# Four graph layers: target rows made by TensorE, a narrower layer-0 table, and degree roots gathered from a table of their own

## What was changed

The row of targets is made by TensorE: it transposes a target column that is broadcast to 128 columns, into PSUM (bank 7 alone in the combined passes, so one buffer), where DVE reads it. The target rows' table, its loads and its SBUF ring go. `layer0_sums` has 128 columns. The degree roots of all nodes are stored as a table of two columns, and the sources' roots are gathered from it by GpSimd during `p0`. `e0` scatters straight from the messages. The sums leave out the products with k > j within a group, and have one PSUM bank in place of two.

```diff
-        Z0 = dram("layer0_sums", (NP + TRASH, DZ))
+        Z0 = dram("layer0_sums", (NP + TRASH, D))
+        CT = dram("degree_roots", (NP, 2))
...
         def sums_of(q):
-            return ps[:, 6 + q % 2, 0:KD]
+            return ps[:, 6, 0:KD]
+        def key_row(phase, b):
+            bank = dict(e0=2 + b % 2, flags=2 + b % 2, e4=2).get(phase, 7)
+            return ps[:, bank, 0:K * P]
...
-            def key_rows(phase, i, b, s):
-                base = KEYS[phase] * NG
-                wait(sp, same_in, base if known(b) and b < UE else base + b - UE + 1)
-                sp.dma_start(krow[:, s, :], KTb[i][b].unsqueeze(0).to_broadcast([P, K * P])).then_inc(key_in[s], 16)
...
             steps(sp, NG, 0, source_rows, UE)
+            sp.wait_ge(roots_by_node, 2)
+            sp.dma_start(CT[0:NB * B, :].rearrange("(b p g) i -> p b (g i)", p=P, g=G),
+                         ctn[:, :].rearrange("p (b e) -> p b e", b=NB)).then_inc(roots_out, 16)
             load_steps(lambda b, s: load_x(b, s, xin, x_full, p0["x_T"], True, xin_in))
...
+            def source_roots(t, s, live):
+                rows_in("c", CT[:, :], eidx[:, SRC, :], lambda k: cslot[:, (t * K + k) * 2:(t * K + k + 1) * 2], t, s)
+            pool.wait_ge(roots_out, 16)
+            each(NG, 0, source_roots)
             after_p0(pool)
...
-            def e0_copies(t, s, live):
+            def e0_fills(t, s, live):
                 group_freed(act, scattered, SCATTERS["e0"], t, s)
-                nc.scalar.activation(sca0[:, s, :].rearrange("p (k f) -> p k f", k=K)[:, :, 0:D],
-                                     messages[:, bass.ds(t, 1), :].rearrange("p a (k f) -> p (a k) f", k=K),
-                                     ACT.Copy).then_inc(sca_in, 1)
                 zero_batch(A3b, t)
...
-                for i in range(2):
-                    nc.vector.tensor_copy(z[:, :, D + i], cSD[:, i, bass.ds(t * C, G)])
...
-                nc.vector.tensor_tensor(mat[:, q % M, :, :], krow[:, q, :].unsqueeze(1).to_broadcast([P, 2 * K, K * P]),
+                nc.vector.tensor_tensor(mat[:, q % M, :, :], key_row(phase, b).unsqueeze(1).to_broadcast([P, 2 * K, K * P]),
                                         keys4[:, bass.ds(b * 2 * K, 2 * K)].unsqueeze(2).to_broadcast([P, 2 * K, K * P]),
                                         ALU.is_equal).then_inc(same_in, 1)
...
+            def key_rows(phase, i, b):
+                base = KEYS[phase] * NG
+                wait(pe, same_in, base + b - (1 if phase in ("e0", "flags") else 0))
+                for k in range(K):
+                    mine = key[:, i, b * K + k:b * K + k + 1]
+                    last = nc.tensor.transpose(key_row(phase, b)[:, k * P:(k + 1) * P], mine.to_broadcast([P, P]),
+                                               ident[:, :])
+                last.then_inc(key_in, 1)
...
                 for j in range(K):
-                    for k in range(K):
+                    for k in range(j + 1):
...
                 if live(t - 5):
                     project(w2, t - 5, tT[:, (s - 5) % 2, :], C, W1s, g3(wide(3)), w2["z_out"])
+                    key_rows("w2", DST, t - 5)
```

More of the change, by code:

```diff
@@ L40 @@
 KD = K * D
-DZ = 144
 HB = NB // 2
@@ L79, in build @@
         out_last = out[(NB - 1) * B:N, :].rearrange("(p g) f -> p (g f)", g=G)
-        AF = T * D + 2 * UE * K * DZ
+        AF = T * D + (UE + 2 * M) * KD
         big = sb("big", [P, AF])
@@ L103, in build @@
         ci, ch, trash_i = r[10].bitcast(I32), r[11].bitcast(F16), r[12].bitcast(I32)
-        r = carve(0, T * D, UE * K * DZ, UE * K * DZ)
-        messages, gat0, sca0 = ring(r[0], NG), ring(r[1], UE), ring(r[2], UE)
-        r = carve(0, U * C * DZ, UE * EC, 2 * EC, U * EC, U * KD)
+        r = carve(0, T * D, UE * KD)
+        messages, gat0 = ring(r[0], NG), ring(r[1], UE)
+        r = carve(0, U * EC, UE * EC, 2 * EC, U * EC, U * KD)
         zt, xt, tT, yt, msg2 = ring(r[0], U), ring(r[1], UE), ring(r[2], 2), ring(r[3], U), ring(r[4], U)
@@ L169, in build @@
         cS, cD = cSD[:, 0, :], cSD[:, 1, :]
+        ctn = sb("degree_roots_by_node", [P, NB * G * 2])
+        cslot = sb("degree_roots_of_source", [P, T * 2])
         cDD = sb("recip_deg_dst", [P, NB * C])
@@ L214, in nodes, with slots @@
             return a if half is None else a[:, half * HB:(half + 1) * HB, :]
+        def slots(table):
+            return table.rearrange("p (b c) -> p b c", c=C)[:, :, G:C]
         def known(v):
@@ L259, in build @@
         CONSTS, KEYS_PADDED = range(1, 3)
-        WEIGHTS, KEY_ROWS, ROOTS, BN_ROOT = range(1, 5)
+        WEIGHTS, ROOTS, BN_ROOT = range(1, 4)
         consts_in = sem("consts_in")
@@ L270, in build @@
         targets = sem("scatter_indices_ready")
-        key_in = sems("key_row_in", UE)
+        roots_by_node, roots_out = sem("degree_roots_by_node_ready"), sem("degree_roots_stored")
+        key_in = sem("key_row_in")
         gathered = sems("gathered", UE)
@@ L309, in build @@
         KEYS = dict(e0=0, flags=1, w2=2, w3=3, w4=4, e4=5)
-        GATHERS = dict(x=0, e0=1, w2=2, w3=3, w4=4, e4=5)
+        GATHERS = dict(x=0, c=1, e0=2, w2=3, w3=4, w4=5, e4=6)
         SCATTERS = dict(e0=0, w2=1, w3=2, w4=3, e4=4)
@@ L471, in _ @@
             after_p5(sp)
-            steps(sp, NG, 0, lambda t, s, live: key_rows("e4", DST, t, s), UE)
             after_edges(sp, "e4")
@@ L483, in _ @@
             steps(sp, NB, 3, p6_loads, UL)
-            sp.wait_ge(trash_in, 16 * 9)
+            sp.wait_ge(trash_in, 16 * 5)
             sp.wait_ge(zeros_in, 16 * 3 * NB)
@@ L529, in rows_out @@
                 j = SCATTERS[phase]
-                pool.wait_ge(sca_in, j * NG + t + 1)
+                if phase != "e0":
+                    pool.wait_ge(sca_in, (j - 1) * NG + t + 1)
                 if not known(t) or t >= 2:
@@ L539, in rows_out, with sca_row @@
                         out=table, out_offset=bass.IndirectOffsetOnAxis(ap=sidxt[:, i, e:e + 1], axis=0),
-                        in_=tile(s, k), in_offset=None, compute_op=ALU.add).then_inc(scattered[s], 16)
-            def sca_row(s, k):
+                        in_=tile(t, s, k), in_offset=None, compute_op=ALU.add).then_inc(scattered[s], 16)
+            def sca_row(t, s, k):
                 return sca[:, s, k * D:(k + 1) * D]
@@ L554, in gather0 @@
                 wait(pool, grouped, t - UE + 1)
-                rows_in("e0", Z0[:, :], eidx[:, DST, :], lambda k: gat0[:, s, k * DZ:(k + 1) * DZ], t, s)
+                rows_in("e0", Z0[:, :], eidx[:, DST, :], lambda k: gat0[:, s, k * D:(k + 1) * D], t, s)
             each(NG, 0, gather0)
             all_groups(pool, gathered, GATHERS["e0"])
-            pool.wait_ge(trash_in, 16 * 9)
+            pool.wait_ge(trash_in, 16 * 5)
             pool.wait_ge(targets, 1)
+            pool.wait_ge(msg_in, NG)
             each(NG, 0, lambda t, s, live: rows_out(
-                "e0", Z0[:, :], SRC, lambda s, k: sca0[:, s, k * DZ:(k + 1) * DZ], t, s))
+                "e0", Z0[:, :], SRC, lambda b, s, k: messages[:, b, k * D:(k + 1) * D], t, s))
             def exchange(phase, table_in, tile, free, table_out):
@@ L575, in _ @@
             pool.wait_ge(targets, 2)
[L576 removed]
+            exchange("w2", Z0[:, :], lambda q, k: zt[:, q, (G + k) * D:(G + k + 1) * D], w2["ua"], A1[:, :])
             after_w2(pool)
@@ L621, in _ @@
             nc.scalar.activation(Wls[:, :], ps[:, 6, D:2 * D], ACT.Copy).then_inc(scalar_at, 1)
[L622 to L625, removed]
             def zero_batch(a, b):
@@ L687, in _ @@
             all_groups(act, gathered, GATHERS["e0"])
-            def e0_copies(t, s, live):
+            def e0_fills(t, s, live):
                 group_freed(act, scattered, SCATTERS["e0"], t, s)
-                nc.scalar.activation(sca0[:, s, :].rearrange("p (k f) -> p k f", k=K)[:, :, 0:D],
-                                     messages[:, bass.ds(t, 1), :].rearrange("p a (k f) -> p (a k) f", k=K),
-                                     ACT.Copy).then_inc(sca_in, 1)
                 zero_batch(A3b, t)
-            steps(act, NG, 0, e0_copies, UE)
+            steps(act, NG, 0, e0_fills, UE)
             after_edges(act, "e0")
@@ L975, in _ @@
             dve.wait_ge(vector_at, PREPARED)
+            by_node = ctn[:, :].rearrange("p (b g i) -> p b g i", g=G, i=2)
+            for i, a in enumerate((cS, cD)):
+                nc.vector.tensor_copy(by_node[:, :, :, i], nodes(a)).then_inc(roots_by_node, 1)
             def scatter_indices(i):
@@ L1002, in body @@
                     m = s % M
-                    dve.wait_ge(key_in[s], nth(KEYS[phase], b, s, NG, 16, UE))
+                    dve.wait_ge(key_in, base + b + 1)
+                    krow = key_row(phase, b)
                     if used:
@@ L1008, in body @@
                         last = nc.vector.scalar_tensor_tensor(
-                            out=same[:, m, k, k * P:], in0=krow[:, s, k * P:K * P], scalar=mine,
```

(48 more changed lines are left out.)

23 lines of the change are left out of this document (4 added, 19 removed).

## What the kernel has to compute

```python
x = ln(x + L0(x))   # relu(segment_sum((x W.T + b)[dst] * r[src] * r[dst], src)), r = rsqrt(degree), self-loops included
x = ln(x + L1(x))   # two GCN convolutions with self-loops, relu between
x = ln(x + L2(x))   # GCN, batch norm, leaky relu; deg_out and deg_in roots
x = ln(x + L3(x))   # three relation weights by edge type, mean over edges, linear, norm
```

## The kernel as it stood

| | |
|---|---|
| time, median of 3 | 6253.39 us (6248.8 to 6258.29) |
| the profiled execution | 6255.38 us, its span 6253.6 us |
| PE / DVE / ACT / POOL busy | 62% / 78% / 52% / 64% |
| DMA | 1695.48 MB, mean 271 GB/s; 662839 packets, 88684 of them under 512 B |

### Profiler output for the unedited kernel

One profiled execution on the slowest core, in us unless ns is written; L12 is line 12 of the kernel. 1 busy time (PEld: TensorE's weight loads), 2 busy tenths in 40 slices (PEclk: granted clock), 3 DMA queues, 4 the chain that ended last, 5 costly groups with the idle time before them and its releaser, 6 DMA issues. The chain is left out here.

```text
span 6253.6 us, 87123 instructions
## 1 busy us (share of the span) xinstructions
PE 3905.8 (62%) x25838; PEld 3245.3 (52%) x25838; DVE 4849.1 (78%) x12364; ACT 3255.5 (52%) x7953; POOL 4009.2 (64%) x2562
## 2 busy tenths in 40 slices
PE   7798710077777677745555589788879900255555
PEld 1297610076767677745555489777768700122222
DVE  8797692198887899977787779899967600699999
ACT  0032111198888677756666622389963311355556
POOL 6603768778888688867777754433338688655554
PEclk9899965599999899976666699899999955677777
DMA  7899998799999999989999999799963244544443
GB/s 281 294 418 358 317 250 189 196 365 367 367 356 325 299 332 331 333 270 320 330 335 329 319 347 418 308 342 346 352 236 81 65 35 35 155 175 178 176 175 140
DMA packets 662839, 1695.48 MB, mean 271 GB/s; under 512 B 88684, under 2 KB 316913, under 8 KB 662381
## 3 DMA queue, kind: packets, MB, share of 16 engines
q1 hardware_dynamic: 384890, 1177.83, 51.5%
q0 software_dynamic: 178752, 146.25, 15.4%
q10 hardware_dynamic: 98738, 365.95, 14.5%
HBM read 935.27 MB, written 754.41 MB: 270 GB/s over the span
## 5 line engine op out<-in xcount | busy, mean ns | idle before, releaser
L1392 PE MATMUL ps<-ident,big 128*128 128x128 f32 x6076 | 823.8, 284 | 726.9 <-ACT big L726 425.8
L1392 PEld LDWEIGHTS ps<-ident,big 128*128 128x128 f32 x6076 | 711.2, 147 | 769.2 <-issue 693.8
L1400 PE MATMUL ps<-weight,big 128*128 128x128 f32 x7448 | 980.1, 287 | 16.4 <-ACT big L721 9.0
L1589 PE MATMUL ps<-big,ident 128*128 128x512 f32 x784 | 461.0, 744 | 785.6 <-POOL big L613 393.7
L1400 PEld LDWEIGHTS ps<-weight,big 128*128 128x128 f32 x7448 | 928.6, 202 | 43.9 <-issue 37.9
L1448 PE MATMUL ps<-big,same_target 128*128 128x128 f32 x2352 | 464.3, 330 | 630.0 <-DVE same_target L1059 505.1
L538 POOL DMA_INDIRECT edge_sums<-scatter_rows,scatter_index x392 | 703.0, 1793 | 151.1 <-issue 119.8
L524 POOL DMA_INDIRECT big<-layer_sums,edges_index x392 | 477.4, 1218 | 435.7 <-DMA layer_sums<-big 279.9
L1448 PEld LDWEIGHTS ps<-big,same_target 128*128 128x128 f32 x2352 | 378.3, 229 | 686.9 <-DVE same_target L1059 555.4
L1589 PEld LDWEIGHTS ps<-big,ident 128*128 128x128 f32 x784 | 180.8, 243 | 1065.1 <-issue 1065.0
L653 ACT ACTIVATE big<-ps 128x1024 f32<-128x1024 f32 (+2 forms) x490 | 459.1, 937 | 522.2 <-PE ps L1392 355.4
(11 more groups left out here) (195 smaller groups left out, 10698.0 us busy)
## 6 DMA issues: line engine op xcount, KB each, us to landing
state<-big SPq DMA_DIRECT2D x196, 640.0 KB, 6.0
big<-state SPq DMA_DIRECT2D x196, 512.0 KB, 6.8
big<-edge_sums SPq DMA_DIRECT2D x196, 512.0 KB, 3.5
big<-in_x_dram SPq DMA_DIRECT2D x194, 512.0 KB, 8.8
key_row<-key_rows SPq DMA_DIRECT2D x588, 128.0 KB, 4.4
projected_1a<-big SPq DMA_DIRECT2D x98, 640.0 KB, 7.5
big<-projected_1a SPq DMA_DIRECT2D x98, 640.0 KB, 7.0
projected_1b<-big SPq DMA_DIRECT2D x98, 640.0 KB, 5.7
```

What stands on the lines that cost most here:

```text
L1392: last = nc.tensor.transpose(out[:, g - cols[0], :], a[:, g * D:(g + 1) * D], ident[:, :])
L1400: last = nc.tensor.matmul(out[:, g, :], a[:, g * D:(g + 1) * D], weight[:, :], start=True, stop=True)
L1589: last = nc.tensor.matmul(ps[:, 2 * (q % U) + h, :], ident[:, :], a, start=k == 0, stop=k == 1)
```

## Measured

The edit saved 2.8% of the run time.

The changed kernel took 6082.84 us (median of 4 runs, 6040.9 to 6110.01) against 6255.84 us for the old one on the same chip: ratio 0.9719, 95% interval 0.9651 to 0.9787. The profiled execution is the shortest one, 6040.9 us, span 6038.8. The 70 us between the shortest and the longest run of one kernel need an explanation too.

A forecast was written before the change was run, and what follows sets the result against it. DMA was taken to bound the first node and last passes, DMA and GpSimd the layer-0 pass, DVE layer 1. 6253 + 55 - 60 - 35 = about 6213, set at 6207 us for GpSimd's gathers; 6125 to 6300 in 8 of 10.

The forecast's parts named there:

- +55 in the first node pass: First node pass: narrower table's store adds 30 us, gathers of the degree roots 25 us net; plus 55 us.
- -60 in the layer-0 pass: Layer-0 combined pass, near its DMA and GpSimd limits: 7% fewer bytes, 0.6 us a step, about 60 us in 98 steps.
- -35 in the last combined pass: Last combined pass, at DMA 1.00 and 331 GB/s: loses 12.8 MB of key rows, some 35 us.
- 30 us for the store: First node pass: 12,544 64-byte pieces ahead of its first load, 68 us at 86 ns each, put at 30 us.
- 25 net for the pass: First node pass: 25,088 packets from 196 gathers, 135 us at 86 ns each, put at 25 us net.
- the 17 us saved: Narrower table: 64 bytes less in each of 100,352 rows, 6.4 MB, some 17 us of DMA.
- GpSimd's wait: First node pass: issuing 196 root gathers takes 252 us, fitting GpSimd's 279.9 us wait if it starts soon.
- The layer-1 pass: Layer-1 combined pass: full on DVE, 200 of 200 us, so it keeps its time.
- has room in these stages: Edge passes: TensorE's two extra transposes replace one float32 product dropped by the triangular sums, and TensorE has room.
- The stages "as they are": Relation stage and the two scatters bound by issue: they stay as they are, no gain or loss.
- The other side: First pass: small packets cost full 86 ns, hold up loads, plus 150 us against 95 won, about 6310 us; slower 0.26.

## Review

### Why the prediction was right in direction and wrong in size

The prediction said 6207 us, 6125 to 6300, from +55 in the first node pass, -60 in the layer-0 pass and -35 in the last combined pass. Measured were 6083 us, outside the range and nearly four times the forecast gain (173 us against 46). In the profiles these three stages came out at +6, -87 and -93 us, and layer 0's own gathers and scatters, which were to stay, at -33. The main cause of the measured outcome is that the target rows no longer pass through SyncE's queue. With every part of the change kept, and only an unread 128 KB row load and its wait put back in each step, the kernel took 6231 us, 0.9999 of the old one (0.9983 to 1.0014). Without the TensorE part but with the rest of the change it took 6176 us, against 6100 for the changed kernel and 6242 for the old one on the same chip: 76 us of 141 are the TensorE part even after what it costs, 65 the rest. An estimate from the three ratios, in us of 6240, taken across two chips: leaving out the loads and the wait gave some 144 (0.9999 to 0.9769), making the rows on TensorE in place of reading them cost some 67 (0.9892 to 0.9999), and the rest of the change gave some 67. Of TensorE's cost 18 us are seen, in the relation layer; where the rest sits no profile shows.

**The row loads were sized by their bytes, and this is the step that failed most.** 12.8 MB at 331 GB/s were to give the last pass 35 us (the quotient is 39); it went from 898 to 805 and 818 us in two profiles. Two things were left out. First, the loads' 1 KB packets are dear for their size: in the trace's packet records of the old kernel's last pass they took 76 ns each (46 in the median), 6.9% of 16 engines' time where their bytes are 4.5% (7,296 x 1024 of 164.8 MB from 2900 to 3400 us). Over the whole pass the 12,544 packets took 71 ns each, 56 us of all 16 engines. Second, each load stood behind a wait for the matrix of eight groups earlier, in the same queue as all big loads and stores: SyncE stood there 200 us in that pass. Without load and wait, DMA in a window of the pass is busy 1.06 of the time with 360 GB/s, before 1.00 with 331. Four profiles without the loads gave the last pass 805 to 840 us, one of them with the wait alone (832, and 6077 us in the total); the loads without the wait gave it 846, both gave 894. So in this pass it is the pair. DMA's packets took 870 us of 16 engines in the old kernel and 818 and 828 in the changed one, and the share of the pass in which they ran was 0.97 with the pair and 1.01 to 1.02 in the changed kernel. The first is the work that the forecast counted too low, the second what it left out. That the second comes of a queue that may not run ahead is argued, not shown.

**The layer-0 pass** was to gain 60 us and gained 87 (829 to 743). The mechanism was named half: the prediction had both DMA and GpSimd as limits, and took the bytes' share, of which 128 of 208 KB a step, 37 of the 60 us, were the target row. GpSimd's scatters went from 1965 to 1677 ns each and its gathers of the table from 1469 to 1277, so its 200 us windows hold 111 instructions in place of 97. It has no idle time but its issue gaps in either kernel, and ScalarE is now busy 197 of 200 us beside it, some 7.1 us in steps of 7.1. So ScalarE likely sets the pass now, and no run tests it. In the profiles the pass was 773 us with the row loads alone put back and 780.5 with loads and wait, so 38 us are the loads with their wait, near the 37. That profile is of the shortest of twelve runs, though, and ten others are 41 to 59 us longer: if those microseconds sit in this pass, the loads give back nearly all of it. The other 49 can't be put down to the narrower table: with rows from memory and the narrow table the pass took 824.5 us in the profiled run, with GpSimd's scatters at 1978 ns. That kernel's other times, four of six some 45 us shorter, fit a pass of 780, but no profile of it shows one.

**The root table** was to cost 55 us and cost 6. The gathers' packets were counted one to a row, 25,088, and the software queue's mean of 86 ns was cut down by guess: 30 us for the store, 25 net for the pass, which with the 17 us saved leaves 42 for the gathers, 27 ns a packet. The page has 6,272 more packets in that queue in all. The packet records show 3,136 of 64 bytes, each with eight rows of 8 bytes, at 22 ns in the mean, and as many of 4 bytes at 9: 6 us over 16 engines. The Trainium skill (DMA: Bandwidth & Descriptors, section SWDGE vs HWDGE vs iDMA) says that a packet may hold up to 64 descriptors; the eight rows seen here lie under that. The table's store is 12,544 pieces of 64 bytes at 16 ns: 206 us of one engine, 13 us over 16, and the pass's first matmul came 8.7 us later (295.3 against 286.6 us). The narrower rows saved 15: the stores of the layer-0 table took 161 ns a packet in place of 179. 6 + 13 - 15 is 4 us, beside the 6 measured. The Trainium skill (DMA: Bandwidth & Descriptors, section Specifications) puts full rate at transfers of 512 bytes and more. The pieces agree with it in bytes a second, 4 per ns against 25 for the table's 4096 bytes in 161 ns, but a piece is cheap by the piece, and that was the question. That the 196 gathers would fit into GpSimd's wait held: they ran from 295 to 556 us, and layer 0's began at 566.

**The layer-1 pass** was to keep its time. It did in one profile (698.9 us against 701.6) and took 763.6 in the other. With this pass's rows alone loaded from memory all four times were 6046 to 6070 us, where the changed kernel's spread from 6041 to 6110. The step that failed is that the rows made by TensorE cost nothing because it "has room in these stages": six of the changed kernel's eight times are above 6085 us, the length that goes with the long pass, and with the rows loaded in this pass none of four. That is likely, with so few runs, and how it comes about is open. One PSUM bank for the row makes TensorE wait in each step until VectorE has read the row before, but TensorE's waits for VectorE's matrices in this pass were 131 us in the old kernel, 134 in the changed kernel's profile with the short pass and 161 in the one with the long pass, and 150 with the rows from memory, which stayed short. In the long pass GpSimd's gathers and scatters take longer (1305 and 1847 ns, against 1124 and 1686) and VectorE falls to 183 of 200 us.

**The stages "as they are".** Layer 0's scatters are not bound by issue alone: 397 us, 371 without the row loads for the flags beside them, 392 with them and their wait back; DMA's share there fell from 0.86 to 0.76. The gathers ahead of them gained 7 us, of which loads and wait put back took 2. In the relation layer the triangular sums and the transposes do cancel nearly, as was said: 340.7 us, 317.3 with the sums alone, 335.9 with both.

**The other side** that the prediction named, 150 us from small packets at 86 ns, was off by the count of packets, 3,136 gathered ones in place of 25,088, and by the price, 22 and 16 ns.

What stays open: why GpSimd's gathers and scatters take two lengths in the same pass of the same kernel, by which the layer-0 pass of kernels that load rows stands at 773 to 780 or 825 to 829 us, and the changed kernel's layer-1 pass at 699 or 764.

### What to carry to other kernels

A small load in a queue of large ones costs more than its bytes: read its packets' time, and above all what the queue waits for ahead of it, in the view of the queue's own waits. Here the last pass took 805 to 840 us with neither or with the wait alone, 846 with the load alone and 894 with both; so put both back together before you size either. And see first how far a pass differs between profiles of kernels that do the same work in it: 28 us beside a wait meant nothing in a pass that ranges over 35. Where a row moves from a deep ring in SBUF to one bank in PSUM, ask who now waits for whom once per step, even if every engine has idle time.

### What the runs showed of the hardware

- GpSimd's indirect DMAs with the same shapes took two lengths: scatters of 128 columns 1.64 to 1.69 or 1.96 us in the layer-0 pass, 1.68 to 1.70 or 1.80 to 1.85 in the layer-1 pass, means over a stage, and the stage's step was two of each and four gaps of 0.3 us. The longer ones came with DMA shares of 1.01 to 1.05 in the layer-0 pass and 0.95 to 1.01 in the layer-1 pass, the shorter with 1.07 and 1.04.
- Gathering 128 rows of 8 bytes took GpSimd 0.94 us at its shortest, as much as 128 rows of 512 bytes; DMA spent 22 ns in the mean on each packet of eight such rows.
- A store of 12,544 pieces of 64 bytes took about 16 ns of one DMA engine for each.
- A broadcast load of 1 KB into 128 partitions took 71 to 76 ns a packet in the full last pass, 46 in the median.
